# Attention and feed-forward block: the diagonal mask moved into spare dimensions of keys and queries, maxima taken two banks at a time, turned queries sent through the score banks

## The chip, the core and the metric

The program runs on one core of one Trainium2 chip. Its engines work side by side and meet at semaphores only: TensorE (PE; its weight loads are shown as PEld), VectorE (DVE), ScalarE (ACT), GpSimd (POOL), and SyncE (SP), which issues the transfers here. Each engine takes its own instructions in program order. The metric is the device time of one execution in microseconds (us), as the median of several runs.

## What is computed

Four batches of 1024 tokens of width 256 go through an attention layer and a feed-forward layer, each between two layer normalisations and with a residual:

```python
q = (x @ Wq + bq).reshape(B, T, 16, 16)      # 16 query heads of 16 dimensions
k = (x @ Wk + bk).reshape(B, T, 4, 16)       # 4 key heads, each shared by 4 query heads
v = (x @ Wv + bv).reshape(B, T, 4, 16)
xq, xk = rope(q), rope(k)                    # rounded to bf16
qk = where(causal, xq @ xk^T, -inf)
attn = softmax(qk) * 256 ** -0.5
x = x + layernorm((attn @ xv) @ Wo + bo)     # of layernorm(x)
x = x + layernorm((sigmoid(h @ w1q.T) * (h @ w2q.T)) @ w3q.T)   # h = layernorm(x), weights ternary
```

The softmax subtracts from each query's scores something near their maximum over the keys that it may see. The kernel computes the scores twice: once to find the maxima, once, with the maximum already subtracted, to exponentiate.

## The kernel before

**Layout.** A head owns a strip of 32 rows (`HR`): 16 dimensions, 3 rows that carry the negated maximum of the query in three bf16 pieces (the keys hold ones there), and 13 rows that are zero. Four heads that share keys make a group (`NG` = 4), and their strips fill the 128 partitions. `tok` holds queries and keys by token. Eight transposes turn a group's queries into dimension-major form, which ACT copies to `qta` (for the maxima) or, once the maxima are in `tok`, to `qtb` (for the scores). `kpad[:, g, h]` holds the keys of group g in the strip of head h and zeros in the other strips; SP fills it from `ktall` by four transfers a group.

**Maxima.** For a group there are 36 units (`A_UNITS`), one for each pair of a query tile and a key tile at or below the diagonal. One matmul (L499) writes 128 queries times 4 heads times 128 keys into one bank of `psA`. For the 8 units on the diagonal a second matmul (L502) adds the causal mask `maskb`. DVE reduces the bank to 4 numbers for each query (L870). Units of groups 1 to 3 go round three banks of `psA`, and unit n waits for the reduction of unit n-3. After the 36th, `split_max` (L879 to L887) writes the pieces to `tok`.

**Scores.** A group has 12 quads (`QUADS`), and each has four score matmuls (L520), one for a head, of 128 keys by up to 512 queries. They go round three banks of `psF`; ACT exponentiates each (L719) and so frees the bank. POOL zeroes what lies above the diagonal (L1071, 8 a group), and PE multiplies two quads at a time by the values (L543), 16 recorded matmuls together, called a values block here.

**Order.** `batch_steps` writes one order for all engines. While group g is scored, the maxima of group g+1 are woven between its scores (`spread`), with the queries of group g+2 turned halfway (`turn_queries`, L467, into the bank `psX`, copied by ACT at L695) and those of group g+1 at the end (`turn_queries_max`, L474, also through `psX`, copied at L708). So groups 0, 1 and 2 of a batch carry the maxima of groups 1, 2 and 3. With group 1 of all batches but the last come 8 statistics of the next batch (L817), with group 2 its 8 normalisations (L831). With group 3 come the next batch's projections, its `turn_keys` (L457), the first part of the attention's output and 14 units of the next batch's group 0; the others of group 0 are spread over the feed-forward part. The first batch's preparation (`START`) stands alone: normalise, project, rotate (POOL, L1051), turn keys, quantise the weights, 36 maxima. There ACT clears `kpad`, a group at a time (`clear_keys`, L766), once ahead of the projections and three times between them (`between`, L770).

**Banks.** `psA` has three banks, `psF` four (three for scores, one for the output of the values), `psX` one: all eight are taken.

## Time and profile before

| | us |
|---|---|
| median of 3 runs | 916.0 (915.17 to 918.06) |
| the profiled execution | 919.46 |
| its span, first to last instruction | 917.7 |
| first batch's preparation | about 0 to 72 |
| batches 0, 1, 2 | about 219 each |
| batch 3 | about 187 |

Times inside a profile count from the span's start. In its lists a line of the kernel, an engine and an operation stand with what is written and read; idle time of an engine is put down to the instruction that ended it. The chain of waits is the work that ended last, followed back from the end, so a line's share of it says how often nothing else was later.

### The profile page before, as it was taken

Reading aid. Unit: us, or ns where it says so; the run is one execution under the profiler, and the core shown is the slowest. Engines: PE = TensorE matmul, PEld = TensorE weight load, DVE = VectorE, ACT = ScalarE, POOL = GpSimd, SP = SyncE. Lnnn points to the kernel's source line nnn. Section 1 sums busy time; section 2 is a strip of 40 time slices with the busy share of each in tenths; the row PEclk is TensorE's granted clock in tenths of the full one; section 3 lists DMA queues with packets and bytes.
Section 4 is the critical chain, followed back from the end, with each engine's and each line's share of the span. In section 5 each row is a group of like instructions: output and inputs, shape, how many; then the busy total and the mean of one; then the engine's idle time right before and its main releaser. Section 6 shows DMA issues by size and latency. Waiting matters only on the chain.

```text
span 917.7 us, 17106 instructions
## 1 busy us (share of the span) xinstructions
PE 769.1 (84%) x4742; PEld 351.9 (38%) x4742; DVE 647.8 (71%) x1357; ACT 504.1 (55%) x1086; POOL 325.7 (35%) x537
## 2 busy tenths in 40 slices
PE   3669999987796999988788799998779799998775
PEld 2323333443443333344335333344344333323433
DVE  4896789655785888767487678865678678745454
ACT  4417676654343677664342567755444378766351
POOL 4401221624554112163366312153445511113366
PEclk9778999998999999999899999999899999999999
DMA  6130000010003100001000300001000200000001
GB/s 189 35 104 1 2 1 2 1 35 13 0 8 94 43 1 2 1 10 27 13 1 27 116 2 1 1 2 35 10 4 7 85 3 1 1 1 1 1 1 47
DMA packets 19723, 21.32 MB, mean 23 GB/s; under 512 B 2720, under 2 KB 17312, under 8 KB 19616
## 3 DMA queue, kind: packets, MB, share of 16 engines
q1 hardware_dynamic: 19616, 20.06, 7.2%
q8 instruction: 47, 0.77, 0.3%
q14 instruction: 60, 0.49, 0.2%
HBM read 11.67 MB, written 4.19 MB: 17 GB/s over the span
## 4 chain that ended last, share of the span: by engine, by line
PE 51%; issue 14%; DVE 14%; POOL 9%; ACT 8%; ACTq 0%; DVEq 0%; POOLq 0%; DMA 0%; SPq 0%
PE psF L543 13%; PE psA L499 10%; PE psF L520 8%; PE psF L609 7%; DVE pmax L870 6%; ACT probs L719 5%; PE psX L581 2%; POOL rs L1051 2%; POOL rt L1031 2%; PE psA L560 2%; PE psA L502 2%; PE psA L447 2%; POOL outb L1105 1%; DVE z L966 1%; ACT qtb L708 1%
## 5 line engine op out<-in xcount | busy, mean ns | idle before, releaser
L870 DVE TENSOR_REDUCE pmax<-psA 128x4 f32<-128x512 f32 x576 | 362.8, 686 | 95.0 <-PE psA L502 49.1
L719 ACT ACTIVATE probs<-psF 128x512 f32<-128x512 f32 (+3 forms) x768 | 324.7, 500 | 152.3 <-PE psF L520 149.8
L520 PE MATMUL psF<-qtb,kpad 128*128 128x512 bf16 (+3 forms) x768 | 232.5, 337 | 21.3 <-ACT probs L719 8.0
L499 PE MATMUL psA<-kpad,qta 128*128 128x512 bf16 x576 | 223.6, 398 | 24.2 <-DVE pmax L870 18.5
L1071 POOL TENSOR_SCALAR_AFFINE_SELECT probs<-probs 128x512 f32<-128x512 f32 x128 | 82.0, 642 | 328.5 <-ACT probs L719 328.5
L520 PEld LDWEIGHTS psF<-qtb,kpad 128*128 128x128 bf16 x768 | 74.3, 99 | 122.0 <-ACT probs L719 64.4
L543 PE MATMUL psF<-probs,vones 128*32 128x512 f32 (+3 forms) x1152 | 110.3, 493 | 3.0 <-POOL probs L1071 2.3
L499 PEld LDWEIGHTS psA<-kpad,qta 128*128 128x128 bf16 x576 | 55.3, 99 | 144.8 <-DVE pmax L870 102.6
L1029 POOL TENSOR_SCALAR ve<-mv 128x1 f32<-128x1 f32 (+1 forms) x104 | 22.1, 212 | 165.0 <-DVE mv L916 118.6
L1094 POOL TENSOR_TENSOR probs<-gt,probs 128x512 f16<-128x512 f32 x48 | 55.5, 1156 | 27.5 <-ACT probs L764 27.5
L1031 POOL TENSOR_TENSOR rt<-ve,neghalf 128x1 f32<-128x1 f32 (+1 forms) x104 | 61.3, 589 | 8.7
L1051 POOL TENSOR_TENSOR rs<-qk,ropes 128x160 f32<-128x160 f32 x64 | 53.0, 847 | 23.7 <-DVE qk L839 23.7
L609 PE MATMUL psF<-xT,w2T 128*128 128x512 f16 x192 | 51.0, 389 | 6.2 <-DVE gt L951 6.2
L609 PE MATMUL psF<-xT,w1T 128*128 128x512 f16 x192 | 52.7, 400 | 2.3 <-ACT xT L747 2.3
L893 DVE RECIPROCAL rsum<-psA 128x16 f32<-128x16 f32 x32 | 8.1, 255 | 61.8 <-PE psA L560 61.8
L502 PE MATMUL psA<-maskb,identb 128*128 128x512 bf16 x128 | 51.3, 401 | 0.0
L754 ACT ACTIVATE sg<-psF 128x512 f32<-128x512 f32 x48 | 28.6, 596 | 38.6 <-PE psF L609 38.6
L543 PEld LDWEIGHTS psF<-probs,vones 128*32 128x32 f32 x1152 | 28.9, 109 | 53.0 <-issue 31.5
L447 PE MATMUL psA<-wqkv,xnT 128*128 128x384 f32 x128 | 48.7, 504 | 0.3 <-ACT xnT L690 0.3
L951 DVE SCALAR_TENSOR_TENSOR gt<-psF,sg 128x512 f32<-128x512 f32 x48 | 33.0, 688 | 19.0 <-PE psF L609 7.5
L543 PE MATMUL psF<-probs,vlast 128*32 128x512 f32 (+3 forms) x384 | 42.8, 570 | 0.0
L839 DVE TENSOR_TENSOR qk<-psA,bqkv 128x320 f32<-128x320 f32 x32 | 15.7, 492 | 30.1 <-PE psA L447 29.0
(100 smaller groups left out, 882.9 us busy)
## 6 DMA issues: line engine op xcount, KB each, us to landing
x_pre<-in_L_attn_x SPq DMA_DIRECT2D x8, 512.0 KB, 4.5
kpad<-ktall SPq DMA_DIRECT2D x64, 64.0 KB, 2.0
x_res<-in_L_attn_x SPq DMA_DIRECT2D x4, 1024.0 KB, 8.1
out<-outb SPq DMA_DIRECT2D x32, 128.0 KB, 1.7
probs<-in_L_ffn_w SPq DMA_DIRECT2D x2, 640.0 KB, 6.7
probs<-in_L_ffn_w SPq DMA_DIRECT2D x1, 704.0 KB, 9.2
wqkv<-in_L_attn_Wq SPq DMA_DIRECT2D x1, 256.0 KB, 4.6
wo<-in_L_attn_Wo SPq DMA_DIRECT2D x1, 256.0 KB, 7.7
```

The source lines that it names most:

```text
L447: mm = nc.tensor.matmul(psA[:, 1 + t % 2, 0:NQKV], xnT[:, t % 2, k * P:(k + 1) * P], wqkv[:, k, :], start=(k == 0), stop=(k == KT - 1))
L499: mm = nc.tensor.matmul(psA[:, bank, :], qta[:, g % 2, qi * P:(qi + 1) * P], kpad[:, g, :, j * P:(j + 1) * P], start=True, stop=(j < qi))
L502: mm = nc.tensor.matmul(psA[:, bank, :].rearrange("p (h k) -> p h k", h=GH), identb[:], maskb[:].rearrange("p (a k) -> p a k", a=1).to_bro ...
L520: nc.tensor.matmul(psF[:, U % S_BANKS, 0:CH - skip], kpad[:, g, h, j * P:(j + 1) * P], qtb[:, g % 2, c * CH + skip:(c + 1) * CH], start=Tr ...
L543: mm = nc.tensor.matmul(psF[HR * h:HR * h + HR, S_BANKS, skip:CH], v, probs[:, Q % RING, h, 0:CH - skip], start=(j == 0), stop=(j == CB * ...
L609: mm = nc.tensor.matmul(psF[:, bank + k % 2, :], w[:, kt, ht * P:(ht + 1) * P], xT[:, part * KT + kt, cc * CH:(cc + 1) * CH], start=(n == ...
L719: nc.scalar.activation(probs[:, Q % RING, h, 0:n], psF[:, U % S_BANKS, 0:n], ACT.Exp).then_inc(exp_done, 1)
L870: nc.vector.tensor_reduce(pmax[:, qi, :, j], psA[:, max_bank(g, u, banks)[0], :].rearrange("p (h k) -> p h k", h=GH), AX.X, ALU.max).then_ ...
L1031: nc.gpsimd.tensor_tensor(rt[:, cols], ve[:, cols], neghalf[:, cols], ALU.pow).then_inc(rstd_done, 1)
L1051: nc.gpsimd.tensor_tensor(half[:, :, :, e], pair[:, :, :, 1 - e], sin[:, :, :, e].to_broadcast([P, NH + NG, HD // 2]), ALU.mult).then_inc( ...
L1071: nc.gpsimd.affine_select(out=v, in_=v, compare_op=ALU.is_ge, fill=0.0, base=0, pattern=[[0, GH], [1, P]], channel_multiplier=-1).then_inc ...
L1094: nc.gpsimd.tensor_tensor(hT[:, cc, 1, ht, :], gt[:, k % 2, :], hT[:, cc, 0, ht, :], ALU.subtract).then_inc(lo_ready, 1)
```

## The change

- **Mask.** `maskb` and its 8 matmuls a group are gone. The 13 spare rows of each strip, 52 over the four strips, hold mask values: `kpad` in every strip and for every tile of keys, the queries in `tok`. A product of the two is a very large negative number where the key is later than the query within a tile, and next to nothing elsewhere. So the matmul of a diagonal unit masks itself, if the queries have their mask rows. ACT makes two copies of the turned queries now: `qtd` with the mask rows, read by diagonal units, and `qta`, multiplied by `not_mask`, by the others. `qtb` is multiplied by `not_mask` as well.
- **Preparation.** A table `masks` (128 x 181 numbers) is loaded right after the first half batches. `set_keys` writes 4096 elements of bf16 for a group where `clear_keys` wrote 2048 of float32. POOL writes the queries' mask rows into `tok` by 32 small `tensor_scalar` of 4 x 13 elements a partition, ahead of `mean_x`.
- **Pairs.** Units of groups 1 to 3 come in 18 pairs. A pair is two matmuls into two adjacent banks of `psA` and one reduction of both banks, 128x1024; pair n waits for the reduction of pair n-2. `psA` has four banks, the fourth being the former `psX`. Group 0 keeps single units, in the new order of units.
- **Turned queries.** `turn_queries` and `turn_queries_max` of groups 1 to 3 take a turn in the ring of the three score banks (`ring_slot`). A place of the ring is free when ACT has finished what stood there three places ago.

```diff
-A_UNITS = [(qi, j) for qi in range(NT) for j in range(qi + 1)]
+PAIRS = ([((qi, j), (qi, j + 1)) for qi in range(NT) for j in range(0, qi, 2)]
+         + [((0, 0), (2, 2)), ((4, 4), (6, 6))])
+A_UNITS = [x for pair in PAIRS for x in pair]
...
-    n = (g - 1) * NA + u
-    return n % A_BANKS, NA + max(0, n - A_BANKS + 1)
+    n = (g - 1) * NP + u
+    return 2 * (n % 2), NA + max(0, n - 1)
...
-        weave = [("max", g + 1, u) for u in range(NA)] + [("split", g + 1)]
+        weave = [("max", g + 1, u) for u in range(NP)] + [("split", g + 1)]
...
+            def ring_slot(b, step):
+
+                n = PLACE[step]
...
+                    pe.wait_ge(exp_done, b * NR + (n - S_BANKS + 1))
+                return psF[:, n % S_BANKS, :]
...
             def turn_queries(b, g):
...
+                turn_tokens(ring_slot(b, ("turn_queries", g)), GH * g).then_inc(s_mm, 1)
...
-                mm = nc.tensor.matmul(psA[:, bank, :], qta[:, g % 2, qi * P:(qi + 1) * P],
-                                      kpad[:, g, :, j * P:(j + 1) * P], start=True, stop=(j < qi))
-                if j == qi:
-                    mm = nc.tensor.matmul(psA[:, bank, :].rearrange("p (h k) -> p h k", h=GH), identb[:],
-                                          maskb[:].rearrange("p (a k) -> p a k", a=1).to_broadcast([P, GH, P]),
-                                          start=False, stop=True)
+                if g == 0:
+                    mm = scores_of(g, *A_UNITS[u], bank)
+                else:
+                    for i in range(2):
+                        mm = scores_of(g, *PAIRS[u][i], bank + i)
                 mm.then_inc(a_mm, 1)
...
+                nc.scalar.activation(qtd[:, g % 2, :], src.bitcast(BF16), copy).then_inc(qtd_ready, 1)
+                nc.scalar.activation(qta[:, g % 2, :], src.bitcast(BF16), rows_of,
+                                     scale=not_mask).then_inc(qta_ready, 1)
...
+            def set_keys(g):
+                nc.scalar.activation(kpad[:, g, :, :].rearrange("p h (n k) -> p (h n) k", k=P),
+                                     mask[:, 0:P].rearrange("p (a k) -> p a k", a=1).to_broadcast(
+                                         [P, GH * NT, P]), copy).then_inc(kpad_set, 1)
...
-                nc.vector.tensor_reduce(pmax[:, qi, :, j],
-                                        psA[:, max_bank(g, u, banks)[0], :].rearrange("p (h k) -> p h k", h=GH),
+                nc.vector.tensor_reduce(pmax[:, places[0]:places[-1] + 1:step, :],
+                                        psA[:, bank:bank + len(places), :].rearrange("p b (h k) -> p b h k", h=GH),
                                         AX.X, ALU.max).then_inc(amax_done, 1)
...
+            pool.wait_ge(mask_in, 16)
+            for t in range(NT):
+                for g in range(NG):
+                    nc.gpsimd.tensor_scalar(
+                        tok[:, t, GH * g:GH * g + GH, HR - MASK_ROWS:],
+                        mask[:, P:P + GH * MASK_ROWS].rearrange("p (h r) -> p h r", h=GH),
+                        1.0, None, ALU.mult).then_inc(more_consts, 1)
```

On PE, behind the first values block of group 0 of a batch, the maxima stand one by one between the scores before, `kpad,qta` being a maximum, `maskb,identb` its mask and `qtb,kpad` a score:

```order
L499 MATMUL psA<-kpad,qta 128x512
L502 MATMUL psA<-maskb,identb 128x512
L519 REGISTER_ALU
L520 MATMUL psF<-qtb,kpad 128x128
L494 REGISTER_ALU
L499 MATMUL psA<-kpad,qta 128x512
L519 REGISTER_ALU
L520 MATMUL psF<-qtb,kpad 128x128
```

and after the change, at the same place:

```order
L534 MATMUL psA<-kpad,qta 128x512 x2
L517 REGISTER_ALU
L572 MATMUL psF<-qtb,kpad 128x128
L517 REGISTER_ALU
L572 MATMUL psF<-qtb,kpad 128x128
L517 REGISTER_ALU
L572 MATMUL psF<-qtb,kpad 128x512
L517 REGISTER_ALU
L572 MATMUL psF<-qtb,kpad 128x512
L550 REGISTER_ALU
L534 MATMUL psA<-kpad,qta 128x512 x2
```

Two maxima stand together and the mask is gone; about two to four scores stand between two pairs.

On PE, halfway through group 0, the queries of group 2 (`identb,tok`) are turned into `psX` before, and the values block (`probs,vones`) follows four steps later:

```order
L453 MATMUL psX<-identb,tok 128x128 x8
L519 REGISTER_ALU
L520 MATMUL psF<-qtb,kpad 128x512
L494 REGISTER_ALU
L499 MATMUL psA<-kpad,qta 128x512
L519 REGISTER_ALU
L520 MATMUL psF<-qtb,kpad 128x512
L494 REGISTER_ALU
L499 MATMUL psA<-kpad,qta 128x512
L536 ISA
L543 MATMUL psF<-probs,vones 32x512 x8
```

After it they go into a score bank:

```order
L534 MATMUL psA<-kpad,qta 128x512 x2
L517 REGISTER_ALU
L495 MATMUL psF<-identb,tok 128x128 x8
L517 REGISTER_ALU
L572 MATMUL psF<-qtb,kpad 128x512
L517 REGISTER_ALU
L572 MATMUL psF<-qtb,kpad 128x512
L588 ISA
L595 MATMUL psF<-probs,vones 32x512 x8
```

The place in the order is the same, but the transposes now have a register computation and a wait of the ring (L517) ahead of them.

On ACT, at `turn_keys` of the next batch, within group 3, two copies of queries stand before the next exponential:

```order
L695 ACTIVATE qta<-psA 128x1024
L693 REGISTER_ALU
L695 ACTIVATE qta<-psA 128x1024
L718 REGISTER_ALU
L719 ACTIVATE probs<-psF 128x512
```

and now four:

```order
L747 ACTIVATE qtd<-psA 128x1024
L748 ACTIVATE qta<-psA,mask 128x1024
L745 REGISTER_ALU
L747 ACTIVATE qtd<-psA 128x1024
L748 ACTIVATE qta<-psA,mask 128x1024
L762 REGISTER_ALU
L790 ACTIVATE probs<-psF 128x512
```

On POOL, in the preparation, the first variance (`ve<-mv`) follows the last constant before:

```order
L1123 MEMSET tok 128x8x4x3
L1029 TENSOR_SCALAR ve<-mv 128x4
L1031 TENSOR_TENSOR rt<-ve,neghalf 128x4
L1029 TENSOR_SCALAR ve<-mv 128x4
L1031 TENSOR_TENSOR rt<-ve,neghalf 128x4
```

and 32 small instructions now stand between the two:

```order
L1197 MEMSET tok 128x8x4x3
L1201 TENSOR_SCALAR tok<-mask 128x4x13 x32
L1103 TENSOR_SCALAR ve0<-mv0 128x4
L1105 TENSOR_TENSOR rt0<-ve0,neghalf 128x4
L1103 TENSOR_SCALAR ve0<-mv0 128x4
```

The variances wait in line behind them.

## Rows read from the trace of the kernel before

**Rows 1.** Page: busy us, share of the span, instructions; clock of the core.
```profile
PE 769.1 (84%) x4742; PEld 351.9 (38%) x4742; DVE 647.8 (71%) x1357; ACT 504.1 (55%) x1086; POOL 325.7 (35%) x537
```
**Rows 2.** Windows: start:end, length, busy us and instructions by engine, clock.
```profile
322.63:353.81 31.18, 29.97 (x208) 11.27 (x204) 26.60 (x57) 23.08 (x53) 7.59 (x13) 1.00 0.01 2
353.81:384.64 30.83, 29.63 (x200) 10.81 (x196) 26.02 (x49) 21.79 (x51) 5.01 (x9) 1.00 0.01 1
756.59:786.27 29.68, 29.10 (x208) 10.93 (x211) 23.44 (x41) 22.39 (x52) 5.09 (x8) 1.00 0.00 1
786.27:815.61 29.34, 28.77 (x200) 10.48 (x204) 23.44 (x41) 21.48 (x52) 5.10 (x9) 1.00 0.01 1
```
**Rows 3.** Chain of waits, shares by line: whole span, 0 to 75, 786 to 816.
```profile
by line: issue 13.7%; PE psF L543 12.9%; PE psA L499 10.2%; PE psF L520 8.1%; PE psF L609 6.7%; DVE pmax L870 6.0%; ACT probs L719 5.3%; PE psX L581 2.3%; POOL rs L1051 2.2%; POOL rt L1031 2.2%; PE psA L560 1.8%; PE psA L502 1.7%; PE psA L4
...
by line: DVE pmax L870 18.0%; PE psA L499 10.0%; PE psA L502 3.7%; issue 3.1%; POOL rs L1051 3.0%; PE psA L453 2.8%; DMA kpad<-ktall 2.6%; PE psF L654 2.6%; DVE oT L985 2.4%; SPq L383 2.3%; PE psF L520 1.9%; ACT ktall L701 1.4%; ACT qtb L70
...
by line: PE psF L543 27.5%; PE psA L499 21.9%; PE psF L520 20.5%; ACT probs L719 19.2%; POOL probs L1071 4.3%; issue 4.0%; PE psA L502 2.9%; ACT oT L729 1.1%; POOLq L352 0.1%
```
**Rows 4.** Chain of waits, 786 to 816: start, us, what (first and last maximum of the part).
```profile
794.45 0.32 PE psA L499
794.77 0.22 PE psA L502
...
808.21 0.27 PE psA L499
```
**Rows 5.** Who waited for the reductions in groups 1 and 2 of batch 1.
```profile
PEld psA L499: 14.2, 37
```
**Rows 6.** Groups by line and shape: count, busy, mean ns, idle before.
```profile
L870 DVE TENSOR_REDUCE pmax<-psA 128x4 f32<-128x512 f32 x576 | 362.8, 686 | 95.0 <-PE psA L502 49.1 <-PE psA L499 39.6 <-issue 5.9
...
L879 DVE TENSOR_REDUCE negm<-pmax 128x32 f32<-128x256 f32 x16 | 6.7, 420 | 0.6
```
**Rows 7.** Windows of L870 alone: length, busy DVE us (count).
```profile
786.27:815.61 29.34, 21.91 (x36) 1.00 0.01 1
```
**Rows 8.** Timeline: ACT around the turning of queries in group 1.
```profile
120.30 1.02 ACT L695 ACTIVATE qta<-psX 128x1024 bf16<-128x1024 bf16 x1
121.22 1.08 ACT L719 ACTIVATE probs<-psF 128x512 f32<-128x512 f32 x2
123.64 0.60 ACT L719 ACTIVATE probs<-psF 128x512 f32<-128x512 f32 x1 [1.33 <-PE psF L520]
```
**Rows 9.** Timeline: around `turn_keys` of the next batch, ACT and PE.
```profile
192.56 2.07 ACT L719 ACTIVATE probs<-psF 128x512 f32<-128x512 f32 x4
...
193.53 0.47 PE L520 MATMUL psF<-qtb,kpad 128*128 128x512 bf16 x1
194.63 0.66 PE L560 MATMUL psA<-ident,oT 128*128 128x128 f32 x4 [0.63 <-DVE on L900]
```
**Rows 10.** Timeline: POOL in the preparation.
```profile
4.55 0.24 POOL L1123 MEMSET tok<- 128x96 bf16 x1 [0.24 <-ACT tok L791]
11.95 0.20 POOL L1029 TENSOR_SCALAR ve<-mv 128x4 f32<-128x4 f32 x1 [7.15 <-DMA ropes<-rope]
```
**Rows 11.** Groups by line and shape: small POOL operations, and a wider one.
```profile
L1029 POOL TENSOR_SCALAR ve<-mv 128x1 f32<-128x1 f32 x96 | 20.5, 214 | 138.9 <-DVE mv L916 118.6 <-DVE mv L961 8.4 <-DVE mv L938 7.5
...
L1060 POOL TENSOR_SCALAR vlast<-vones 128x256 f32<-128x256 f32 x4 | 3.5, 865 | 12.4 <-issue 12.3
```
**Rows 12.** Page, DMA issues: transfer, queue, size, us from issue to landing.
```profile
wqkv<-in_L_attn_Wq SPq DMA_DIRECT2D x1, 256.0 KB, 4.6
```
**Rows 13.** Timeline: ACT between projections, and DVE's last addition of the last tile.
```profile
27.16 0.40 ACT L690 ACTIVATE xnT<-psA 128x256 f32<-128x256 f32 x1
27.42 1.93 ACT L767 ACTIVATE kpad<-zero 128x2048 f32<-128x2048 f32 x1
29.23 0.41 ACT L690 ACTIVATE xnT<-psA 128x256 f32<-128x256 f32 x1
...
32.03 0.49 DVE L839 TENSOR_TENSOR qk<-psA,bqkv 128x320 f32<-128x320 f32 x1
```

More of the change, by code:

```diff
@@ L483, in max_unit, with scores_of @@
+            def scores_of(g, qi, j, bank):
+                turned = qtd if j == qi else qta
+                return nc.tensor.matmul(psA[:, bank, :], turned[:, g % 2, qi * P:(qi + 1) * P],
+                                        kpad[:, g, :, j * P:(j + 1) * P], start=True, stop=True)
             def max_unit(b, g, u, banks=2):
-                qi, j = A_UNITS[u]
-                U = g * NA + u
                 bank, left = max_bank(g, u, banks)
                 if u == 0:
-                    pe.wait_ge(qta_ready, b * NG + (g + 1))
@@ L490, in max_unit @@
                     pe.wait_ge(kpad_in[g], FROM + b * 16 * GH + 16 * GH)
-                if U == 0:
-                    pe.wait_ge(qta_ready, b * NG + 2)
+                    pe.wait_ge(qtd_ready, b * NG + (g + 1))
+                    if g < 2:
+                        pe.wait_ge(qta_ready, b * 2 + (g + 1))
+                    else:
+                        pe.wait_ge(exp_done, b * NR + PLACE["turn_queries", g] + 1)
+                if g == 0 and u == 0:
+                    pe.wait_ge(qta_ready, b * 2 + 2)
@@ L603, in up @@
                 elif k == 0:
-                    pe.wait_ge(exp_done, b * NG * NQ * GH + NG * NQ * GH - (S_BANKS - 1 - bank))
+                    pe.wait_ge(exp_done, b * NR + max(n for n in range(NR) if n % S_BANKS == bank) + 1)
                 else:
@@ L683, in _ @@
             start_counts(act, sig_done)
-            copy = ACT.Copy
+            copy, rows_of = ACT.Copy, ACT.Identity
             def turn_x(b, t):
```

177 lines of the change are left out of this document (107 added, 70 removed).

## The prediction

> **What bounds the kernel now.** I read the page's busy times first: PE is busy for 84% of the span, DVE 71%, ACT 55% [rows 1]. That names a candidate only, so the next view is the table of windows over four stretches, each from one copy of `qtb` to the next, that is, one group's scores with the next group's maxima: groups 1 and 2 of batch 1, then of batch 3 [rows 2]. PE is busy for all but 0.6 to 1.2 us in each, at the full clock. Batch 3 has no statistics and no normalisations to weave in, so its groups are a natural experiment: the same PE work, but 3.16 us (group 1) and 2.58 us (group 2) less of DVE. They are 1.50 and 1.49 us shorter. So in batch 3 PE sets the pace, and in batches 0 to 2 about half of what DVE does more appears in the time (1.50 / 3.16 = 0.47, 1.49 / 2.58 = 0.58): the two engines hinder each other at the maximum steps, where PE waits for a bank in its fixed order. ACT has 7 to 9 us to spare in each stretch. The chain of waits agrees: in the group of batch 3 it runs through values, maxima and scores of PE, and through ACT's exponentials (19%), and not through DVE [rows 3]. There are 12 such groups, 3 in each batch.
>
> **Part 1, the mask matmuls.** A mask matmul that is queued directly behind another takes 0.22 us of the chain [rows 4], and 8 masks are 1.7 us a group. Not all of it is on the path. The whole chain has 1.7% in L502, 15.6 us of 917.7, for 128 masks [rows 3], and in the group of batch 3 2.9% of 30 us, that is 4 of the 8. The others stand where ACT's exponentials of narrow quads set the pace, at the start and the end of the group. The new order also moves maxima. In the part between the first values block and the one at 808.49 the chain of batch 3 has 23 maxima, listed from 794.45 to 808.21 [rows 4], and 4 masks: 27 matmuls. In the changed order 12 pairs, 24 matmuls, stand in that part, since the two maxima that filled the group's end are pulled forward. So PE's path gets shorter by 3 x 0.22 = 0.7 us, in all 12 groups. Bounds: 0 and 1.7.
>
> **Part 2, reductions of two banks.** A reduction of 256 elements takes 0.420 us and one of 512 takes 0.686 [rows 6], so 256 elements more cost 0.266, and 1024 should take 0.686 + 2 x 0.266 = 1.22 us against 2 x 0.686. Back to back they overlap: 36 take 21.9 us, 0.608 each [rows 7]; taking the same step for the data (0.532 for 512), the overhead that remains is 0.076, and a pair costs 1.14 instead of 1.22. The saving is 0.08 to 0.15 a pair, 1.4 to 2.7 us for 18. In batch 3 and in group 0 DVE isn't the limit, and it's worth nothing. In groups 1 and 2 of batches 0 to 2 half of it counts: 0.5 x 1.6 = 0.8 us in 6 groups. Below nothing too: pair n waits for pair n-2, and DVE can start only when both banks are written, 0.2 us later than with one.
>
> The groups together: 12 x 0.7 + 6 x 0.8 = 13.2 us less. Bounds: 0 (coarser waits eat it) and 12 x 1.7 + 6 x 1.35 = 28.5.
>
> For part 2 there is a rule in the Trainium skill, "VectorE: DVE Perf Modes", the section on the TRN2 errata: a VectorE operation from PSUM costs 120 cycles beside its elements, and `tensor_reduce` has only the 1x rate. At its 0.96 GHz the saved 120 cycles would be an estimated 0.125 us a pair, 2.25 us a group, and my 0.8 would become 1.1. Its single reduction comes to an estimated 0.658 us where the trace has 0.686, so the trace's own steps stay in the sum.
>
> **Part 3, masks elsewhere.** Of the 15.6 us some 9 belong to the 12 groups (0.75 each) and 2.8 to the first preparation; 3.5 us remain in groups 3 and the feed-forward parts of batches 0 to 2, where group 0's maxima are. Other waits stand close behind there (output chain between PE, DVE and POOL). I take 2.5 us less; bounds 0 and 3 x 8 x 0.22 = 5.3.
>
> **Part 4, the turned queries in the ring.** ACT makes one copy of 1024 more, 1.02 us [rows 8], twice a batch. Behind the old copy it works off two exponentials and then stands idle for 1.33 us until PE is through the values block: the extra copy fits into that hole. In the ring the transposes need the exponential of three places ago, and the second score behind them needs the one before the copies. PE reaches that score only after the copy has begun at 120.30, and the exponential that it would need has ended by then, so here nothing is lost. In batch 3, where PE is never held up, I take some 0.3, hence an average of 0.15: 8 x 0.15 = 1.2 us more; bounds 0 and 8 x 1.02 = 8.2. The turning at the end of a group stands behind the same exponentials as before and costs nothing: what it needs is older than the values block ahead of it.
>
> **Part 5, the turned keys.** In `turn_keys` ACT makes five copies instead of three, and four exponentials wait behind them (192.56 would become 194.6) [rows 9]. The score at 193.53 needs the second of those banks, so it goes to about 195.2. The next four transposes at 194.63 waited for DVE anyway [rows 9] and stand behind that score: they slip by 0.6 to 0.9 us rather than by the full 2.04. I take 0.85 for each of three batches: 2.6 us more; bounds 0 and 6.1. In the first preparation the same copies end no later than the transfer of the keys.
>
> **Part 6, the preparation.** Nothing else runs beside it, so its whole chain counts.
> POOL: 32 small operations stand ahead of the first variance, whose result DVE waits for to normalise. The trace has none of 52 elements; 1 element takes 0.214 us and 256 take 0.865 [rows 11], which gives 0.214 + 51 x 0.00255 = 0.34, and about 0.30 from start to start, as neighbours overlap by some 0.05. That is 9.6 us. They wait for the mask table, which is issued where `wqkv` was, at about 2.2 us, and should take the 4.6 that it took [rows 12]: from 6.8 to 16.4. Before, POOL slept from 4.79 to 11.95 for the table of rotations [rows 10]. So 16.4 - 11.95 = 4.5 us more. Bounds: 0.15 apiece (a bare memset of constants) gives 0, 0.60 gives 14.
> ACT: `clear_keys` takes 1.93 for 2048 elements of float32 [rows 13]. A copy of 1024 elements of bf16 takes 1.02 [rows 8], so elements and not bytes count, and 4096 take 3.6. The tile period was 2.07 (27.16 to 29.23) and becomes 3.8: three such periods are 5.1 us more. Some is hidden: from the last tile's copy at 29.23 PE needs some 2 us for its projection, which is then ready 0.8 us before DVE took it at 32.03. And with a later start the raw weights, for which ACT waited ahead of these passes, have landed. I take 4.0.
> Maxima: masks make up 3.7% of the chain's first 75 us [rows 3], 2.8 us, but DVE's reductions (18% of it) stand right behind them; I take 0.8 less, between 0 and 2.8.
> Sum of part 6: 4.5 + 4.0 - 0.8 = 7.7 us more; bounds 1 and 19.
>
> The Trainium skill, "GPSIMD Engine Reference", section 3.1 on elementwise cycles, has a best case of about 1.8 cycles an element at 1.2 GHz for one-input operations, and names two software hops for each instruction's dispatch. By the element rate alone the 52 elements are an estimated 0.08 us, so nearly all of the price is in the dispatch, 32 times. With the 0.214 of the trace as the fixed part that would be 0.25 from start to start, and the sum would be about 1.6 us lower.
>
> **The sum.** -13.2 - 2.5 + 1.2 + 2.6 + 7.7 = -4.2 us against the profiled execution's 919.46, which gives 915.3. That execution is 3.5 us above the median of the runs; against 916.0 the forecast is 912.
>
> **The rivals.**
> *R1, PE's whole saving counts.* All 16 groups' masks leave the path (128 x 0.22 = 28 us), the smoother reductions remove PE's waits for DVE, and the preparation costs its expected 8 us: 916 - 28 + 8 + 4 = 900. For it: PE is busy nearly throughout. Against: half the masks aren't on the chain. A milder form, with 20 us, gives 906.
> *R2, the preparation.* The small POOL operations take 0.60 from start to start, strided rows of 13 being slower. Then the first variance comes at 26 us, and the sum is -4.2 + 9.6 = +5.4: 921. It decides from 0.43 us apiece, where the sum is nil. For it: rows of 13 with a stride are unlike any small POOL operation in the trace. Against: a stored row of 256 costs only 0.65 above the fixed part [rows 11], so 52 would have to cost more than half as much.
> *R3, coarser waits.* PE finds the two banks of a pair still held, more often than it found one; with no other banks to fill it stands, scores come late, and ACT stands behind them. If groups gain nothing, 916 + 13.2 - 4.2 = 925; if a third, 920. It decides where a group gains under 0.75 us. For it: PE's weight loads already waited for the reductions 37 times in two groups, 14.2 us in all [rows 5]. Against: a pair is due every 1.67 us (30 / 18), so pair n-2 has 3.3 us for matmuls and reduction of some 1.7; a single unit had 2.5 us for 0.9. The slack of 1.6 is the same.
> *R4, nothing moves.* Gains and prices cancel within 0.3%.
>
> **Chances.** Forecast with its mechanism (907 to 913): 0.36. R1: 0.13. R4, 913.25 to 918.75: 0.24. R2: 0.13. R3: 0.14. A measurement of this kernel can't tell less than 0.3%, 2.75 us, from no change. Faster by more: 0.36 + 0.13 = 0.49, less a part that ends just above 913.25: 0.48. Within: 0.25. Slower: 0.27. The range for 8 in 10 leaves out the far ends of R1 and R3 and part of R2: 902 to 922.
>
> **What would show it.** In the profile after: `ve<-mv` at about 16.4 us; ACT's filling of `kpad` 3.6 us; the addition for the last tile near 40.5 (was 32.03); the first scores near 80 (were 72); reductions of 1.22 us; groups 1 and 2 of batch 1 at 29.7 and 29.3 us, those of batch 3 at 29.3 and 28.6; no more waits of DVE for PE than before. Wrong would be: a preparation longer by over 11 us, groups that aren't shorter, or ACT idle time ended by scores that grows in the half with the turned queries.

## The result, and the profile after

| | median of the runs | ratio to the kernel before |
|---|---|---|
| before | 917.03 us (4 runs) | |
| changed | 938.66 us (937.34 to 941.58, 4 runs) | 1.024 [1.0205, 1.0275] |

The forecast was 912, with 902 to 922 as its range. The kernel is slower by 2.4%, and outside it. In the profiled executions the span went from 917.7 to 935.9 us, with nearly the same mean clock (0.946 and 0.944), so the 18.2 us are to be found in the order of the work. First the page's busy times of the changed kernel, which answer to [rows 1]:

```profile
PE 744.5 (80%) x4563; PEld 337.9 (36%) x4614; DVE 639.4 (68%) x1141; ACT 526.9 (56%) x1102; POOL 335.6 (36%) x567
```

The change removed work: 128 mask matmuls from PE (its weight loads went from 4742 to 4614; of the matmuls themselves some records are missing) and 216 reductions from DVE. PE is busy 24.6 us less and DVE 8.4 less, in a span that is longer. The time is in waits.

To see where, I divided each trace at ACT's copies of `ktall` and of `qtb`, whose starts the timeline gives. That makes four parts: the preparation up to the first `qtb`; the 12 groups; the three stretches from a copy of `ktall` to the next `qtb` (turning of keys, then the feed-forward part and the next batch's group 0 maxima), and the rest. This is worked out from the starts, for all kernels of this study but one that was run twice. The last column tells how far the profiled execution lies from the median of that kernel's runs, since a table of single executions is only as good as that:

| us | preparation | 12 groups | 3 key stretches | rest | span | clock | profiled - median |
|---|---|---|---|---|---|---|---|
| before | 70.6 | 404.2 | 268.3 | 174.7 | 917.7 | 0.946 | +2.4 |
| changed | 82.4 | 400.6 | 277.8 | 175.1 | 935.9 | 0.944 | -0.9 |
| rows16 | 76.6 | 401.2 | 272.9 | 176.5 | 927.3 | 0.943 | +4.5 |
| single | 81.7 | 385.6 | 275.4 | 177.4 | 920.2 | 0.948 | -0.1 |
| both | 77.1 | 386.7 | 272.4 | 178.4 | 914.5 | 0.935 | +1.4 |
| tworeds | 77.0 | 406.2 | 270.5 | 177.1 | 930.8 | 0.945 | -0.6 |
| nomask | 67.9 | 394.8 | 264.4 | 174.6 | 901.7 | 0.956 | -0.5 |
| onecopy | 81.9 | 400.5 | 280.9 | 175.2 | 938.5 | 0.942 | +0.6 |
| both_onecopy | 77.5 | 385.0 | 264.3 | 178.1 | 904.9 | 0.949 | +1.4 |
| cheap2 | 69.4 | 388.1 | 268.2 | 177.3 | 902.9 | 0.949 | -2.3 |
| dvecopy | 74.7 | 390.7 | 266.0 | 177.4 | 908.8 | 0.942 | +4.2 |
| cheap_onecopy | 70.8 | 387.2 | 266.2 | 174.4 | 898.6 | 0.955 | -2.5 |
| dvelate | 70.9 | 387.6 | 266.1 | 177.1 | 901.8 | 0.947 | +1.3 |

The forecast had +7.7 for the preparation, -12.0 for the groups (-13.2 and the ring's +1.2) and about 0 for the key stretches (-2.5 and +2.6). Measured: +11.8, -3.6 and +9.5. So the forecast is 4 us too low in the first, 8 in the second and 9 in the third. Two of the signs that it had named for being wrong are there: a preparation longer by over 11 us, and groups that aren't shorter (those of batch 3, below).

**The preparation, first half.** The timeline of the changed kernel, POOL, then ACT, then DVE (start, length, engine, line, operation):

```profile
6.88 9.59 POOL L1201 TENSOR_SCALAR tok<-mask 128x52 bf16<-128x52 f32 x32 [2.08 <-DMA mask<-masks]
16.55 0.20 POOL L1103 TENSOR_SCALAR ve<-mv 128x4 f32<-128x4 f32 x1
...
27.59 3.62 ACT L838 ACTIVATE kpad<-mask 128x4096 bf16<-128x4096 f32 x1
...
40.69 0.49 DVE L911 TENSOR_TENSOR qk<-psA,bqkv 128x320 f32<-128x320 f32 x1 [1.72 <-PE psA L489]
```

Against [rows 10] and [rows 13] the variance moved from 11.95 to 16.55 (forecast 16.4) and the last tile's addition from 32.03 to 40.69 (forecast 40.5). 32 small POOL operations take 9.59 us, 0.30 from start to start; the forecast had 9.6, and the lower price of 0.25 that it worked out beside that did not come.

**The keys.** What follows was not in the forecast. The chain of waits of the changed kernel from 40 to 64 us:

```profile
by line: DVE pmax L943 37.8%; DMA kpad<-ktall 28.2%; issue 13.6%; SPq L424 7.9%; ACT ktall L755 4.3%; POOL rs L1126 3.9%; DVE tok L932 3.0%; PE psA L495 2.6%; PE psA L534 2.6%; POOLq L1133 0.2%; POOLq L1144 0.2%; POOLq L365 0.1%; DVEq L929 
...
44.49 1.03 ACT ktall L755
...
47.63 6.77 DMA kpad<-ktall
54.40 0.05 issue
54.45 0.62 PE psA L534
55.07 0.02 issue
55.09 9.06 DVE pmax L943 x15
```

A transfer of turned keys into `kpad` is the last thing that the first maximum waits for, and it takes 6.77 us. In the kernel before, the chain from 34 to 46 us has at this place

```profile
39.25 1.98 DMA kpad<-ktall
```

The windows of the changed kernel (start:end, length, busy us of PE, PEld, DVE, ACT, POOL, clock, share of the 16 DMA engines, GB/s), and then of the kernel before at the corresponding place:

```profile
50.00:57.00 7.00, 2.55 (x11) 1.38 (x12) 1.91 (x4) 0.00 (x0) 0.00 (x0) 0.50 0.07 25
57.00:64.00 7.00, 5.96 (x32) 2.58 (x30) 7.00 (x12) 3.24 (x4) 0.00 (x0) 0.87 0.08 27
```

```profile
38.00:45.00 7.00, 4.05 (x18) 1.82 (x16) 5.60 (x7) 1.51 (x3) 0.00 (x0) 0.50 0.38 96
45.00:52.00 7.00, 6.29 (x34) 2.57 (x32) 6.70 (x12) 2.46 (x4) 0.00 (x0) 0.86 0.55 167
```

The next-to-last number is the reading: 0.07 of 16 engines, that is about one engine at work, where before there were 0.38 and 0.55 (in the second of these, loads of the next batch's `x` have begun beside the keys; the first has keys alone). The diff shows why the transfer could differ: it copied 32 rows and now copies `HR - MASK_ROWS` = 19. By the Trainium skill, "DMA: Bandwidth & Descriptors", the section on why a DMA increments its semaphore by 16, a copy that SP issues is spread over the largest number of engines, up to 16, that divides the slowest dimension: 16 for 32 rows, but one for 19. The 0.07 agrees, and the first experiment puts it to the test.

**The groups.** Windows of the changed kernel for the stretches of [rows 2]:

```profile
335.20:366.40 31.20, 28.61 (x197) 10.25 (x204) 25.87 (x39) 23.97 (x54) 7.52 (x12) 1.00 0.00 1
366.40:396.50 30.10, 27.88 (x189) 9.73 (x190) 25.42 (x31) 21.96 (x51) 5.10 (x8) 1.00 0.00 1
773.80:803.90 30.10, 28.28 (x197) 10.33 (x204) 22.90 (x23) 23.66 (x53) 5.10 (x8) 1.00 0.00 1
803.90:833.60 29.70, 27.88 (x189) 9.93 (x196) 22.90 (x23) 21.76 (x52) 5.10 (x8) 1.00 0.00 1
```

Forecast were 29.7 and 29.3, then 29.3 and 28.6. In batch 3 the groups became longer than before, 30.1 and 29.7 against 29.68 and 29.34, though DVE has 0.5 us less to do and PE 8 matmuls fewer. (The reductions save 1.0 us of DVE there; part of that goes to the reduction of `pmax`, which has a new layout and takes 617 ns in the mean, where [rows 6] had 420. The forecast had put that at nothing.) PE now stands 1.8 us where it stood 0.6. The chain of waits of the last one, taken from 803.8 to 833.7, has a new member, DVE's reductions, against the last line of [rows 3]:

```profile
by line: PE psF L595 27.6%; ACT probs L790 19.2%; PE psA L534 17.5%; DVE pmax L943 15.8%; PE psF L572 11.9%; issue 5.0%; POOL probs L1146 4.3%; ACT oT L800 1.1%; POOLq L393 0.1%
...
820.08 1.85 PE psF L595 x16
821.93 0.55 PE psA L534 x2
822.49 0.02 issue
822.51 2.37 DVE pmax L943 x2
824.88 0.05 issue
824.92 0.60 PE psA L534 x2
```

Here is the wait in full: the values block ends, PE writes a pair (0.55 us) and right behind it a second one, DVE reduces both (2.37 us), and only then may PE write the pair that needs the second one's banks. The timeline adds what DVE did before, and the pair between, which waited for the first one's banks. DVE came into that block with two pairs and ran dry in it:

```profile
818.90 2.35 DVE L943 TENSOR_REDUCE pmax<-psA 128x8 f32<-128x1024 f32 x2
...
820.01 1.92 PE L595 MATMUL psF<-probs,vones 128*32 128x512 f32 x16
...
822.51 5.75 DVE L943 TENSOR_REDUCE pmax<-psA 128x8 f32<-128x1024 f32 x5 [1.26 <-PE psA L534]
...
823.79 0.60 PE L534 MATMUL psA<-kpad,qta 128*128 128x512 bf16 x2 [0.24 <-DVE pmax L943]
```

DVE stood 1.26 us. A wide reduction takes 1217 ns in the mean of 216 (forecast 1.22).

### The profile page after: what moved, and what is told of

Same layout as the page of the kernel before. It is cut to its first block, busy times and chain, and to the rows that moved or that the text cites. A ratio compares the mean times of both kernels' runs of the same rounds, so it can differ in the third digit from the quotient of the medians.

```text
span 935.9 us, 16316 instructions
## 1 busy us (share of the span) xinstructions
PE 744.5 (80%) x4563; PEld 337.9 (36%) x4614; DVE 639.4 (68%) x1141; ACT 526.9 (56%) x1102; POOL 335.6 (36%) x567
## 4 chain that ended last, share of the span: by engine, by line
PE 43%; DVE 17%; issue 17%; POOL 11%; ACT 6%; DMA 3%; SPq 1%; POOLq 0%; DVEq 0%; ACTq 0%
PE psF L595 13%; DVE pmax L943 10%; PE psA L534 9%; PE psF L661 7%; PE psF L572 5%; ACT probs L790 5%; DMA kpad<-ktall 3%; POOL rs L1126 3%; PE psA L633 2%; POOL rt L1105 2%; POOL probs L1146 1%; PE psA L684 1%; POOL outb L1180 1%; PE psA L612 1%; PE psA L489 1%
## 5 line engine op out<-in xcount | busy, mean ns | idle before, releaser
L943 DVE TENSOR_REDUCE pmax<-psA 128x8 f32<-128x1024 f32 (+1 forms) x360 | 348.1, 1003 | 107.1 <-PE psA L534 106.8
L572 PE MATMUL psF<-qtb,kpad 128*128 128x512 bf16 (+3 forms) x717 | 194.5, 334 | 24.4 <-ACT probs L790 17.0
L534 PE MATMUL psA<-kpad,qta 128*128 128x512 bf16 x448 | 153.6, 402 | 41.7 <-DMA kpad<-ktall 13.6
L534 PEld LDWEIGHTS psA<-kpad,qta 128*128 128x128 bf16 x448 | 37.4, 100 | 114.7 <-DVE pmax L943 59.2
L684 PE MATMUL psA<-w3T,probs 128*128 128x256 f16 x384 | 47.1, 272 | 11.9 <-DVE z L1040 10.4
L534 PE MATMUL psA<-kpad,qtd 128*128 128x512 bf16 x128 | 46.6, 400 | 6.2 <-DVE pmax L943 6.2
L825 ACT ACTIVATE sg<-psF 128x512 f32<-128x512 f32 x48 | 28.6, 595 | 38.4 <-PE psF L661 38.4
L684 PEld LDWEIGHTS psA<-w3T,probs 128*128 128x128 f16 x384 | 36.3, 97 | 22.1 <-issue 13.6
```

The source lines that it names most:

```text
L534: return nc.tensor.matmul(psA[:, bank, :], turned[:, g % 2, qi * P:(qi + 1) * P], kpad[:, g, :, j * P:(j + 1) * P], start=True, stop=True)
L572: nc.tensor.matmul(bank[:, 0:CH - skip], kpad[:, g, h, j * P:(j + 1) * P], qtb[:, g % 2, c * CH + skip:(c + 1) * CH], start=True, stop=Tru ...
L684: mm = nc.tensor.matmul(down_bank(t)[:, 0:D], hT[:, cc, n % 2, n // 2, tt * P:(tt + 1) * P], w3T[:, n // 2, :], start=(n == 0), stop=(n == ...
L943: nc.vector.tensor_reduce(pmax[:, places[0]:places[-1] + 1:step, :], psA[:, bank:bank + len(places), :].rearrange("p b (h k) -> p b h k", ...
```

## The experiments

My theory was now that there are two causes, the transfers on one engine and the coarse waits of the pairs (the rival R3 of the prediction). Its rival was that the additional copies of the queries on ACT cost the time in groups and key stretches. What the removed masks were worth was measured too. "The kernel before" was run on the same chip each time, with medians of 915.8 to 917.0. The chips differ from session to session, so some differences between sessions are given by the ratios too.

**rows16: the transfers alone.** The three rows of ones aren't sent with the keys any more, but filled once at the start.

```diff
-                        sp.dma_start(kpad[HR * h:HR * h + HR - MASK_ROWS, g, h, :],
-                                     ktall[HR * g:HR * g + HR - MASK_ROWS, :]).then_inc(kpad_in[g], 16)
+                        sp.dma_start(kpad[HR * h:HR * h + HD, g, h, :],
+                                     ktall[HR * g:HR * g + HD, :]).then_inc(kpad_in[g], 16)
```

> The changed kernel with each transfer of keys cut from 19 rows to the 16 rows of the head's dimensions; the three rows of ones are filled once, early in the preparation, from a small constant. Theory A (the 19-row transfers are the largest part of what was lost: in the profile after they reach 22 to 26 GB/s together, against 60 to 180 in the profile before, and PE's first maximum waits 7.8 us for them): the first maximum starts at about 50 us instead of 54.4, each of batches 0 to 2 loses the wait of PE for keys, in all 10 to 14 us less than the changed kernel, about 926. Rival B (the keys are late because their copies on ACT and the issue are late, and the transfer is hidden): under 3 us less, about 937.

924.58 us, 1.010 [1.007, 1.013] to before. That is 14.1 us less than the changed kernel (12.8 by the two ratios). The chain, which had 6.77 us for the transfer, now has

```profile
46.53 1.98 DMA kpad<-ktall
```

and the windows have three times the share of DMA engines:

```profile
45.00:50.00 5.00, 2.00 (x11) 0.92 (x10) 4.44 (x5) 3.46 (x4) 0.00 (x0) 0.50 0.21 46
50.00:57.00 7.00, 6.38 (x35) 3.27 (x34) 7.00 (x13) 2.43 (x3) 0.00 (x0) 0.74 0.21 45
```

In the table the gain lies where keys are turned: 5.8 us in the preparation, 4.9 in the key stretches, none in the groups (this profiled execution lies 4.5 us above its median, so the table shows less than the runs). The last key transfer that the first maximum waits for takes 4.8 us less, and as long as the one of 32 rows took before. That the 19 rows are a cause is shown.

**single: the pairs alone.** Groups 1 to 3 take their maxima one bank at a time again, in rotation over the four banks that `psA` now has; masks, copies and transfers stay as changed.

```diff
-    n = (g - 1) * NP + u
-    return 2 * (n % 2), NA + max(0, n - 1)
+    n = (g - 1) * NA + u
+    return n % 4, NA + max(0, n - 3)
```

> The changed kernel with single maxima again in groups 1 to 3, round the four banks of psA, one reduction of 512 each; masks in the spare rows, turned queries in the ring and 19-row transfers as they are. Theory C (pairs in two slots make PE wait for DVE behind every values block and eat what the masks gave): groups 1 and 2 of batch 1 go from 31.14 and 30.16 us to about 30.3 and 29.5, and 12 groups give 8 to 12 us less than the changed kernel, about 929. Rival D (the ring and ACT's second copy hold the groups up, not the pairs): within 3 us of the changed kernel; if reductions of two banks help, some 5 us more than it.

922.18 us, 1.0078 [1.0048, 1.0107]: 16.5 less (14.9 by the ratios) than the changed kernel, where 8 to 12 were expected; 15.0 of it lie in the 12 groups. The windows:

```profile
329.70:359.50 29.80, 27.94 (x197) 10.72 (x204) 26.49 (x57) 23.36 (x53) 7.60 (x13) 1.00 0.01 2
359.50:388.90 29.40, 27.43 (x189) 10.24 (x196) 26.04 (x49) 21.38 (x52) 4.98 (x9) 1.00 0.00 1
757.60:786.70 29.10, 27.76 (x197) 9.82 (x199) 23.53 (x41) 23.32 (x54) 5.08 (x9) 1.00 0.01 1
786.70:815.30 28.60, 27.25 (x189) 9.35 (x190) 23.52 (x41) 21.40 (x52) 5.07 (x9) 1.00 0.00 1
```

29.8, 29.4, 29.1 and 28.6: within 0.2 of the four lengths that the prediction gave, without the pairs to which it had ascribed part of them. That they agree is chance, as part 4 below shows. DVE is busier and the groups are shorter. In group 2 of batch 3, by the groups of instructions, changed kernel first, then this one (count, busy, mean ns, idle before them):

```profile
L943 DVE TENSOR_REDUCE pmax<-psA 128x8 f32<-128x1024 f32 x18 | 20.9, 1219 | 6.6 <-PE psA L534 6.6
```

```profile
L939 DVE TENSOR_REDUCE pmax<-psA 128x4 f32<-128x512 f32 x36 | 21.9, 680 | 4.9 <-PE psA L534 4.9
```

On DVE the pairs save 1.0 us of work and cost 1.7 us of standing still.

**tworeds: what of the pair is at fault.** From rows16, pairs kept: DVE waits for both banks and returns both, but reduces them by two instructions of 512. If a wide reduction as such were slow, this would be faster.

```diff
+                for i, place in enumerate(places):
+                    red = nc.vector.tensor_reduce(pmax[:, place:place + 1, :], ...
+                red.then_inc(amax_done, 1)
```

> The changed kernel with 16-row transfers and pairs as they are (both banks awaited and given back together), but DVE reduces a pair by two instructions of 512 instead of one of 1024. If it is the awaiting of two banks at once that costs, it stays with the run of 16-row transfers or some 1 to 5 us above it, 925 to 929. If it is the wide reduction itself (a slower read over two banks), it drops to near 908.

933.15 us, 1.0194 [1.0174, 1.0215], 8.6 above rows16, more than the 1 to 5 expected. So the wide instruction helps (5.0 us in the groups by the table), and what costs is that maxima are handled in twos: tworeds and both (below) have the same reductions, the same transfers and the same four banks, and differ by 18.3 us. The balance of the pairs is -8.6 + 18.3 = +9.7. That is the rival R3: that pairs cost more than they save is shown by these runs, and that PE waits for their banks by the chain above. Three things go with a pair, though: two maxima stand together in PE's order, DVE starts only when both are written, and both banks come free together. No run took these apart.

**both: the two together.** Rows16 and single in one kernel.

> The changed kernel with both edits: 16-row transfers of keys and single maxima over four banks. If the two losses are independent, 14.1 and 16.5 us add: 938.7 - 30.6 = 908, faster than the kernel before. If they overlap in part (the late keys hid behind the pairs), 912 to 916.

914.83 us (10 runs), 0.9988 [0.9972, 1.0005], which can't be told from the kernel before. It is 23.8 below the changed kernel, where the two alone add to 30.6. By the ratios the gap is 4.6 us instead of 6.8, and as each ratio is uncertain by up to 0.35% (3.2 us), it isn't clear of noise. The gain in the groups is whole (386.7 against single's 385.6), but in the key stretches one has 272.4, hardly below rows16, and the rest is 3.3 us longer than in the changed kernel, at a mean clock of 0.935, the lowest in the table. Single alone had gained 2.4 in the key stretches, and rows16 alone 4.9. Why the clock is lower I can't say.

**nomask: what the masks cost.** The kernel before without its 128 mask matmuls (so its maxima of diagonal tiles are taken over unmasked scores), nothing else.

> The kernel before without its 128 mask matmuls, so the maxima leave the causal mask out; all else as before. It prices what the change can win on PE. Theory (0.7 us in each of 12 groups and 3 to 4 us elsewhere): 10 to 13 us less than the kernel before, about 905. Rival (the groups are paced by PE and DVE in turn, and a shorter PE only waits more for DVE): 3 to 6 us less, about 912.

903.97 us, 0.9881 [0.9849, 0.9912]: 11.9 us less (10.9 by the ratio). The prediction had 12 x 0.7 + 2.5 + 0.8 = 11.7. By the table 9.4 are in the groups (it had 8.4), 3.9 in the key stretches (2.5), 2.7 in the preparation (0.8); these add to more than 11.9, as the profiled execution of the kernel before lies 2.4 above its median. Two of the parts hold what masks can't have done. 1.3 of the 2.7 lie ahead of the first copy of `ktall` (at 34.95 us against 36.26), where no mask matmul has run. And the stretches of groups 1 and 2, which hold nothing but groups, are 0.51 to 0.57 us shorter in batches 0 to 2, and 0.60 and 0.38 in batch 3, not 0.7 (which counted on the new order of the maxima as well; nomask keeps the old one). The rest of the 9.4 lies in the stretches of group 0.

**onecopy and both_onecopy: the copies of the queries.** The changed kernel, and both, without ACT's second copy (`qtd`); the maxima of diagonal tiles then have no mask.

```diff
-                turned = qtd if j == qi else qta
+                turned = qta
...
-                nc.scalar.activation(qtd[:, g % 2, :], src.bitcast(BF16), copy).then_inc(qtd_ready, 1)
```

> The changed kernel without the second copy: ACT writes only qta, and diagonal units read it as the others do, so the maxima leave the causal mask out (no mask in the maxima, all else is computed). Theory: ACT's extra copies cost 1 to 2 us at each of three turnings of keys and 0.15 us at each of 8 turnings in the ring, 4 to 7 us less than the changed kernel, about 933. Rival D (the ring is what holds the groups up): over 10 us less, and groups 0 and 1 shorten by more than 0.7 us each.

939.70 us, 1.0262 [1.0225, 1.03]: no gain at all. While keys are late and pairs coarse, ACT's copies are hidden. As a cause by itself the rival is out.

> The kernel of both edits without ACT's second copy of the turned queries (diagonal units read qta, so the maxima leave the causal mask out). The single run without that copy gained nothing while the keys came late. If the late keys hid it, it gives 1 us or more at each of three turnings of keys now, 3 to 6 us less than the kernel of both edits, about 904. If ACT has room for the copies, within 1.5 us of it, about 908.

905.21 us, 0.9876 [0.9855, 0.9897], 9.6 below both. With the two causes gone the kernel does get faster without the copies, by more than the 3 to 6 us expected, and 8.1 of it lie in the key stretches. Windows behind the third turning of keys, of both and then of both_onecopy (copy of `ktall` at 622.8 and 616.3):

```profile
622.00:628.00 6.00, 4.33 (x27) 3.13 (x26) 0.68 (x2) 5.21 (x7) 0.00 (x0) 0.50 0.12 27
628.00:634.00 6.00, 5.68 (x26) 3.83 (x30) 2.65 (x7) 3.74 (x9) 0.00 (x0) 0.71 0.18 39
```

```profile
616.00:622.00 6.00, 4.47 (x32) 3.17 (x31) 1.36 (x4) 5.59 (x9) 0.00 (x0) 0.80 0.14 30
622.00:628.00 6.00, 5.87 (x39) 3.30 (x40) 3.77 (x10) 1.84 (x4) 0.75 (x2) 1.00 0.16 35
```

With the copies PE is at its lower level (0.50, that is 1.2 GHz) in the whole first window and partly in the second; without them it has the full clock in the second. That the copies bring the lower clock isn't shown, however. At this turning it fell some 1.4 us ahead of the copy of `ktall`, and so ahead of the copies of queries, in both kernels. And its mean over the 15 us behind each of the three copies of `ktall`, taken from windows, differs as much between turnings of one kernel as between kernels:

| clock behind the turning of keys | first | second | third |
|---|---|---|---|
| both | 0.66 | 0.81 | 0.71 |
| both_onecopy | 0.77 | 1.00 | 0.93 |
| cheap2 (below; copies as in both) | 0.90 | 0.66 | 0.91 |
| cheap_onecopy (below) | 0.89 | 0.89 | 0.90 |

So a large part of the 8.1 us goes with the clock, and how much the copies have to do with that stays open.

**cheap and cheap2: the fills.** Both, with `kpad` filled by four DVE copies of a bf16 pattern instead of ACT's four passes, and the mask rows of `tok` by four DVE operations instead of 32 on POOL.

```diff
+                nc.vector.tensor_copy(kpad[:, g, :, :].rearrange("p h (n k) -> p (h n) k", k=P),
+                                      mask16[:].rearrange("p (a k) -> p a k", a=1).to_broadcast(
+                                          [P, GH * NT, P])).then_inc(kpad_set, 1)
```

> The same with a cheap preparation: DVE, which stands idle from 8.7 to 17.9 us, writes the mask rows of tok in 4 operations (POOL had 32) and of kpad in 4 copies from a bf16 mask (ACT had 4 of 3.6 us). Theory (part 6 of the prediction: preparation longer by 8.2 us up to the copy of the keys, and nothing hides it): that copy goes from about 43.6 back to 36 us and the whole drops by 7 to 8 us, about 900. Rival (what follows waits for other things, as the raw weights): 3 us or less.

904.63 us, 0.9887 [0.9863, 0.9911], 10.2 below both where 7 to 8 were expected; once more, beside the kernels that follow: 906.87, 0.9906 [0.9892, 0.992]. One kernel on two chips thus differs by 2.2 us. DVE's timeline:

```profile
8.71 4.63 DVE L1081 COPY kpad<-mask 128x4096 bf16<-128x4096 bf16 x4
13.26 1.23 DVE L1086 CAST tok<-mask 128x416 bf16<-128x416 f32 x4
```

5.8 us, which lie beside POOL's wait for the table of rotations and its first root, do what cost POOL 9.59 and ACT 4 x 3.62. The preparation is 7.7 us shorter than that of both; the prediction had put these fills at 4.5 + 4.0.

> The kernel with 16-row key transfers, single maxima, four wide fills of the key tiles and four VectorE additions for the mask rows, run again beside the two that follow, so that all three are compared on one chip. By every theory 903 to 906 us, its turnings of keys again 24.2 us after the last score batch, and the first score after a turning of keys about 5 us behind ScalarE's key copy.

**cheap_onecopy.** The same edit as onecopy, on cheap.

> The kernel of cheap2 with no second copy of the queries at all, at any turning; the maxima of diagonal tiles are taken of unmasked scores, so a part of the computation is left out. It bounds what dvecopy can reach. Theory A: 895 to 898 us (the same 7 to 10 below cheap2 that the copies cost with slow fills). Theory B: 901 to 902 us.

902.92 us, 0.9872 [0.985, 0.9894], 4.0 below cheap2. That is what the prediction had for the copies (2.6 + 1.2 = 3.8), with 2.0 of it in the key stretches; the two kernels' runs overlap (904.61 to 908.27 and 900.37 to 907.12), so it is known to some 2 us only. My expectation of 7 to 10 was wrong: the 9.6 of both_onecopy don't carry over to this kernel.

**dvecopy and dvelate: the copies on DVE.** DVE stands idle at each turning of keys, so it makes the second copy of queries 0 and 1, each behind ACT's read of the same bank.

```diff
+            def turn_keys(b):
+                for g in range(2):
+                    dve.wait_ge(qta_ready, b * 2 + (g + 1))
+                    dve.wait_ge(a_mm, FROM + b * NM)
+                    nc.vector.tensor_copy(qtd[:, g, :], psA[:, 1 - g, :].bitcast(BF16)).then_inc(qtd_ready, 1)
```

> The kernel of cheap2, with the second copy of queries 0 and 1 at each turning of keys made by VectorE (which stands idle there for 5 us) in place of ScalarE; ScalarE then has three copies there instead of five, 3.2 us in place of 5.3, and VectorE ends its second about 4.3 us after the key copy starts. Theory A (ScalarE's longer row of copies holds back the scores behind it, TensorE waits and falls to its lower clock there, some 2 to 3 us at each of three turnings): 897 to 900 us, 5 to 8 below cheap2, each stretch from key copy to the first batch of scores 1.5 to 2.5 us shorter, and the first score after each turning within 4 us of the key copy. Theory B (the copies cost only what part 5 of the forecast said, 0.85 us for each of three turnings): 902 to 903 us. Theory C (the first maxima wait for VectorE's second copy instead): within 1 us of cheap2.

906.31 us, 0.9903 [0.9888, 0.9917], the same as cheap2, where I had expected 5 to 8 less. Not because nothing came of it: the key stretches are 2.2 us shorter, but the preparation is longer, by 3.7 from the copy of `ktall` to that of `qtb`. Its chain shows the cause, DVE's rounding of weights (`oT`) behind the copies, which in cheap2 lay beside the transfer of the keys:

```profile
41.25 0.07 DVE qtd L938
41.31 0.54 issue
41.86 1.02 DVE oT L1060
...
45.69 0.03 DVE oT L1063
45.72 1.70 issue
47.42 12.64 DVE pmax L947 x21
```

In cheap2 the corresponding line is `42.07 12.65 DVE pmax L941 x21`, 5.35 us earlier; 3.7 of that arose behind the copy of `ktall`, and the 1.6 ahead of it are in dvelate and cheap_onecopy as well. So in dvelate ACT makes the copies of the first preparation again, and DVE those of the three later turnings.

> The kernel of dvecopy, but with ScalarE making the second copies in the first preparation again, so that VectorE makes them only at the three later turnings of keys. In dvecopy the first preparation was 3.8 us longer than in cheap2, as VectorE's rounding of the first weights had slipped behind these copies and the first maxima came behind that. Theory A2 (that was the whole loss, and the later turnings each gained about 0.7 us, 2.1 in all): the stretch from key copy to the first batch of scores in the preparation is 33.0 us again, and the time 902 to 903.5 us, some 3 to 4 below dvecopy. Rival (the later turnings gained nothing, and the clock decides): 904.5 to 907.

902.22 us (900.73 to 903.51, 5 runs), 0.984 [0.9822, 0.9857]: 4.1 below dvecopy (5.8 by the ratios). The stretch from key copy to `qtb` in the preparation is 33.1 us again (36.8 in dvecopy), and the kernel leaves nothing of the computation out. It is the fastest version that doesn't, 36 us under the changed kernel and 1.6% under the kernel before.

## Why the prediction was wrong

Step by step:

- **Part 1 and part 3, the masks: right in the sum.** 11.7 us forecast, 11.9 measured by nomask. The parts fit less well: some 0.5 us where a stretch holds nothing but a group, for 0.7, and more elsewhere.
- **Part 2, pairs: wrong, and the rival R3 in its place.** The step that failed is the sentence "The slack of 1.6 is the same". It compared a pair's mean period (1.67 us) with its mean work, and two slots with three. But maxima don't come evenly: between values blocks they come every 0.5 us, and in a block of 1.9 us none. What counts is how much work DVE has in stock when PE enters a block, and how soon PE gets a bank after it. Two slots of two banks hold as much when full, but a slot is refilled only when both its reductions are over, and DVE starts only when both are written. I had priced the gain of the pairs at 4.8 us in 6 groups, and the loss at nothing beyond "0.2 us later". Measured: 8.6 gained by the wide reduction (rows16 against tworeds), 18.3 lost by handling maxima in twos (tworeds against both). The rival had a chance of 0.14 and 920 to 925 us; rows16, which has the pairs and quick transfers, took 924.58.
- **Part 4, the ring: the price was too high, and its other side was missed.** The table has 1.7 us in the groups between both and both_onecopy, and 0.9 between cheap2 and cheap_onecopy, which looks like the 1.2. But in group 1, whose stretch holds a turning of queries and nothing else that differs, the copies cost 0.01 to 0.06 us (29.77, 29.79, 29.76 and 29.09 in both, 29.72, 29.74, 29.72 and 29.07 in both_onecopy), where the forecast had 0.15, and 0.3 in batch 3. Most of the 1.7 lies in one stretch that also holds the end of a feed-forward part (41.76 against 40.62). What was missed: with `psX` in the rotation `psA` has four banks, and the groups of both_onecopy (four banks) take 385.0 us where those of nomask (three) take 394.8. In batches 0 to 2 the stretches of groups 1 and 2 are 0.9 us shorter each (30.65 and 30.31 became 29.74 and 29.36 in batch 1), in batch 3 they are 0.0 and 0.4 shorter. So in batch 1 single reached the forecast lengths by some 0.5 us from the masks and 0.9 that the forecast did not have. That the 0.9 come from the bank is argued from two kernels that also differ in other things; the fourth bank was not tried alone.
- **Part 5, the turned keys: wrong, the largest miss beside part 2.** The step that failed is the transfer, which the sum has at nothing. "In the first preparation the same copies end no later than the transfer of the keys" held (in the changed kernel ACT's copies end at 49.36 us, the transfer at 54.40), but it took the transfer as unchanged, though the diff changes its rows from 32 to 19. It was worth 14.1 us (12.8 by the ratios), and what isn't in the sum isn't in the range either. The 2.6 for the copies themselves isn't settled: without them the key stretches are 2.0 us shorter in cheap2, 8.1 in both, and 3.1 longer in the changed kernel.
- **Part 6, the preparation: right for what it priced.** 16.55 for 16.4, 3.62 for 3.6, 40.69 for 40.5. Up to the copy of `ktall` the preparation is 8.2 us longer, for 8.5. What came on top, 4.1 us in all, lies behind that copy and is the transfer again. R2 did not happen: 0.30 us from start to start.

Taken together: the two missed steps make 23.8 of the 26.7 us by which the changed kernel missed the forecast. Without part 2's gain of 4.8 the sum is -4.2 + 4.8 = +0.6, so 916.6 us, and both, which has neither the pairs nor the 19-row transfers, took 914.83. That it comes so near is luck in part. By the table the groups of both are 17.5 us shorter than before, where the sum without the pairs has 7.2; against that stand 4.1 us more in the key stretches and 3.7 in the rest, where the sum has 0.1 and nothing.

## What to carry to other kernels

When a diff alters the shape of a transfer, price it as a new transfer even if it gets smaller: look at the share of DMA engines in a window, and keep the row count at one that spreads (16 or 32 here, not 19). When two buffers are merged into one that is awaited as a whole, don't compare mean periods; count what the consumer has in stock through the producer's longest pause. And a fill or copy is cheapest on the engine that waits there anyway, if nothing else of that engine is queued behind it, as dvecopy and dvelate show.

## What the hardware showed that I had not expected

- Copies of 19 rows (38 KB each) run at some 25 GB/s with 0.07 of the DMA engines busy, and queue behind one another: the one that released the first maximum, the fourth, landed 6.77 us after its issue, with 16 rows 1.98. At 25 GB/s four such copies are an estimated 6.2 us.
- ACT's copy of 1024 bf16 elements takes 1.03 us with a constant scale and 1.13 with a scale read from a column (and the function `Identity` in place of `Copy`; the two weren't tried apart):

```profile
L748 ACT ACTIVATE qta<-psA,mask 128x1024 bf16<-128x1024 bf16 x8 | 9.0, 1128 | 0.0
L747 ACT ACTIVATE qtd<-psA 128x1024 bf16<-128x1024 bf16 x8 | 8.2, 1027 | 0.0
```

The Trainium skill, "ScalarE: Activation LUTs", the section "What ACT_TABLE_LOAD costs", has some 93 ns for each such operand; the trace's 101 is near it. I had taken 1.02 for all of them.

- DVE makes the same copy from the same bank in 0.69 us:

```profile
L938 DVE COPY qtd<-psA 128x1024 bf16<-128x1024 bf16 x8 | 5.5, 692 | 14.0 <-ACT qta L749 14.0
```

- The same removal (the `qtd` copies) was worth nothing, 4.0 and 9.6 us in three kernels, with mean clocks that went from 0.944 to 0.942, from 0.949 to 0.955 and from 0.935 to 0.949. What sets PE's clock after a turning of keys in one kernel and not in the other stays open, and with it whether rows16 and single together really gain less than apart.
